# A decoder layer on one core: moving nine small pieces of matmul between the key tiles, and moving the mask copies behind the queries

## The chip, the cores and the metric

The kernel runs on one core of a Trainium2 chip. The metric is the device time of one execution in microseconds (us), less is better. Engines are named as in the profile: PE is the matrix engine (PEld its weight loads), ACT the scalar engine, DVE the vector engine, POOL the GpSimd engine, SP the engine that issues the DMAs here.

## The reference

One decoder layer over 32 batches of 56 query tokens with 128 features: causal self-attention with one head of 64, cross-attention with 16 heads of 8 over 1500 context tokens under a mask, and a feed-forward block with ternary weights. Each of the three parts gets a layer norm in front and a residual sum behind. The change is in the cross-attention:

```python
def xattn(query, ctx, mask, Wq, bq, Wk, bk, Wv, bv, Wo, bo):   # query [32,56,128], ctx [32,1500,128]
    Q, K, V = (heads(x @ W.T + b) for x, W, b in ((query, Wq, bq), (ctx, Wk, bk), (ctx, Wv, bv)))  # 16 heads of 8
    scores = einsum('bhqd,bhkd->bhqk', Q, K) / sqrt(8)
    scores = where(mask[:, None] == 0, -1e9, scores)
    return merge(einsum('bhqk,bhkd->bhqd', softmax(scores), V)) @ Wo.T + bo
x = x + attn(layernorm(x), w_qkv, w_out, b_out)               # causal
x = x + xattn(layernorm(x), ctx_1024, mask, ...)
x = x + ffn(layernorm(x), W_fc, ln_w, ln_b, W_proj)           # sign weights, exact gelu, norm between
```

## The kernel before

A prologue does the self-attention of all batches and the constants. Then 34 steps follow, one for each batch b from -2 to 31 (`run_steps`, L313): steps -2 to 1 are written out, steps 2 to 27 are a loop of 13 rounds with two steps each (u = 0 and u = 1), steps 28 to 31 are written out again. An epilogue does the feed-forward block.

A step b works on three batches at once. For batch b it computes scores, exponentials and weighted values. For batch b+1 it computes the values, brings the keys into their final layout through a scratch in memory, and prepares queries and mask. For batch b+2 it turns the context and computes the keys. The 1500 keys of a batch are 12 tiles of 125, and the step is written out over these tiles t = 0 to 11. Each engine has its own program in that order; semaphores join them, and no planner reorders anything. Within an engine everything is in order.

PE, in `step` (L805): at each tile t eight matmuls for the scores into half of the psS banks (L819); the same half was last read by the exponentials of tile t-2. Then `piece(s, t)` (L705), if the tile has one: a context third is turned (TURNED, L718), or a third of the keys is multiplied (KEYED, L727), or a third of the values (VALUED, L742). All nine pieces of a step go through the two banks of psA, so a piece waits until the one that used its bank before has been read out. At t = 1, 4, 7, 10 `weigh_run` (L761) follows with three tiles of weighted values (48 matmuls, L756); the run at t = 1 belongs to the tiles 9 to 11 of the batch before. At t = 2 one matmul (L844) spreads what DVE found in the mask (`some_d`), and at t = 7 of a u = 0 step four matmuls project the output (L773). At t = 8 a small matmul (L868) bounds the scores; from it DVE judges (`judged`) whether the batch needs its maxima subtracted.

```python
TURNED, KEYED, VALUED = {0: 0, 1: 1, 3: 2}, {4: 0, 5: 1, 6: 2}, {7: 0, 8: 1, 9: 2}
```

ACT: at each t the exponentials of the tile (L555), and behind them the piece's copy: the turned context (L563) or the upper half of the keys (L570).

DVE: at t = 0 `mask_of` (L1198) reads the mask of batch b+1, at t = 1 `sums`, at t = 3 `queries` (L1219, its last operation at L1236 raises qe_ready), at t = 4 to 6 the lower half of the keys (L1257) with its largest value (L1143), at t = 4 `divided` (L1172), at t = 7 to 9 the values are copied out of psA (L1269, raises v_ev).

POOL: eight copies of the finished mask rows into `stack` (L476). They wait for the mask rows and for the scores of the batch before.

SP, one queue: load of the context for batch b+3, two loads of the keys into `stack` (L398), mask load for batch b+2 (L370, L371), wait for qe_ready, store of the queries (L408), wait until it has landed, two loads of the queries (L412), store of the keys (L418).

Of the kernel before, what the change touches and what calls it, by code (L numbers as in the profile page):

```python
# [28 lines left out]
ACT = mybir.ActivationFunctionType  # L29
# [35 lines left out]
def decoder_layer(nc, x, ctx, mask, w_qkv, w_out, b_out, Wq, bq, Wk, bk, Wv, bv, Wo, bo,  # L65
# [33 lines left out]
    with es:  # L99
# [234 lines left out]
        FLAG_AT = 8  # L334


        TURNED, KEYED, VALUED = {0: 0, 1: 1, 3: 2}, {4: 0, 5: 1, 6: 2}, {7: 0, 8: 1, 9: 2}

        block = es.enter_context(nc.Block())

# [1 line left out]
        def _(sp):  # L342
# [30 lines left out]
            def step(s):  # L373
                b = s.b

                val = (lambda v: sp.snap(v)) if s.inside else (lambda v: v)
                n1, n2, n3 = val(b + 1), val(b + 2), val(b + 3)
                tr_free, sc_free = val(NJ * (b + 2)), val(KT * b)
                st_1, low_2 = val(16 * (s.half(1) + 1)), val(NJ * (b + 3))
                if s.has(0):  # L380
                    sp.wait_ge(calm_ready, n1)
                    with sp.If(is_calm(sp, s) == 0):

                        sp.wait_ge(nmax_ready, n1)
                        sp.dma_start(qs[CROW:CROW + 1, s.u, :, :], nmaxT[:, :]).then_inc(shift_ld, 16)
                    with sp.Else():
                        sp.sem_inc(shift_ld, 16)
                if s.has(3):

                    at_least(sp, tr_done, tr_free)  # L390
                    load_ctx(n3, s.par(3))
                if s.has(1):

                    at_least(sp, sc_done, sc_free)

                    sp.wait_ge(k_st[s.par(1)], st_1)
                    for h in range(2):
                        sp.dma_start(stack_rows(s.par(1), 2 * GR * h, 2 * GR * (h + 1)),  # L398
                                     khl_v[s.par(1)]).then_inc(stack_ld[s.par(1)], 16)
                if s.has(2) and s.has(1):  # L400

                    sp.wait_ge(mask_used, n2)
                    load_mask(n2)
                if s.has(1):


                    sp.wait_ge(qe_ready, n2)
                    sp.dma_start(qhl_st[s.par(1)], qhl[:, :, :, :].rearrange("d h t n -> d h (t n)")  # L408
                                 ).then_inc(q_st[s.par(1)], 16)
                    sp.wait_ge(q_st[s.par(1)], st_1)  # L410
                    for h in range(2):
                        sp.dma_start(qs[2 * GR * h:2 * GR * (h + 1), s.par(1), :, :], qhl_v[s.par(1), h]  # L412
                                     ).then_inc(qs_ld[s.par(1)], 16)
                if s.has(2):


                    sp.wait_ge(klo_ev, low_2)
                    sp.dma_start(khl_d[s.u], khl[:, :, :]).then_inc(k_st[s.u], 16)  # L418
# [12 lines left out]
        def _(pool):  # L431
# [36 lines left out]
            def step(s):  # L468

                if s.has(1):  # L470

                    pool.wait_ge(mb_ready, s.b + 2)
                    at_least(pool, sc_done, KT * s.b)
                    pool.sem_inc(rep_open, 1)
                    for g in range(G):
                        nc.gpsimd.tensor_copy(stack[CROW:ROWS, s.par(1), g * S2:(g + 1) * S2].bitcast(I32),  # L476
                                              mb[CROW:ROWS, :].bitcast(I32)).then_inc(rep_done, 1)
# [5 lines left out]
        def _(act):  # L483
# [54 lines left out]
            def step(s):  # L538
                b = s.b
                for t in range(KT):  # L540
                    if s is FIRST and t == 5:
                        std(4, NP // 2, NP)
                    if s is FIRST and t == 7:
                        queries_half(1)
                    if s is LAST and t == 3:

                        std(5, 0, NP - 1)
                    if s is LAST and t == KT - 1:
                        for n in range(2):
                            ffn_tokens(n)  # L550
                    if s.has(0):

                        act.wait_ge(sc_done, KT * b + t + 1)
                        at_least(act, pv_done, KT * b + t - 5)
                        nc.scalar.activation(  # L555
                            probs[:, t % 6, :].rearrange("p (h n) -> p h n", h=2),
                            psS[0:KP, 2 * (t % 2):2 * (t % 2) + 2, 0:G * GQ // 2], ACT.Exp).then_inc(exp_done, 1)
                    if s.has(2) and t in TURNED:
                        j = TURNED[t]

                        act.wait_ge(tr_done, NJ * (b + 2) + j + 1)
                        at_least(act, vp_done, NJ * (b + 1))
                        nc.scalar.copy(ctxT[:, s.u, j * JW:(j + 1) * JW], psA[:, j % 2, 0:JW]).then_inc(ctxT_ev, 1)  # L563
                    elif s.has(2) and t in KEYED:
                        j = KEYED[t]
                        act.wait_ge(kp_done, NJ * (b + 2) + j + 1)

                        if j == 0:
                            at_least(act, k_st[s.par(1)], 16 * (s.half(1) + 1))
                        nc.scalar.activation(khl[:, 0, j * JW:(j + 1) * JW], psA[:, (j + 1) % 2, 0:JW], ACT.Identity,  # L570
                                             bias=bk_c[:, :]).then_inc(khi_ev, 1)

            run_steps(act, step)
# [27 lines left out]
        def _(pe):  # L601
# [103 lines left out]
            def piece(s, t):  # L705

                b = s.b
                if t in TURNED and s.has(2):
                    j = TURNED[t]

                    if j == 0:
                        pe.wait_ge(ctx_ld[s.u], 32 * (s.half(2) + 1))
                        at_least(pe, klo_ev, NJ * (b + 2))
                        at_least(pe, v_ev, NJ * (b + 1))
                    if j == 2:
                        pe.wait_ge(ctxT_ev, NJ * (b + 2) + 1)
                    for n in range(TPB):
                        last = nc.tensor.transpose(psA[:, j % 2, n * KP:(n + 1) * KP], cin[:, s.u, TPB * j + n, :],  # L718
                                                   ident[0:KP, 0:KP])
                    last.then_inc(tr_done, 1)  # L720
                elif t in KEYED and s.has(2):
                    j = KEYED[t]

                    pe.wait_ge(ctxT_ev, NJ * (b + 2) + min(j + 2, NJ))
                    if j == 2:
                        pe.wait_ge(klo_ev, NJ * (b + 2) + 1)
                    nc.tensor.matmul(psA[:, (j + 1) % 2, 0:JW], wkT[:, :], ctxT[:, s.u, j * JW:(j + 1) * JW],  # L727
                                     start=True, stop=True).then_inc(kp_done, 1)
                elif t in VALUED and s.has(1):
                    j = VALUED[t]  # L730

                    if j < 2:
                        if s.has(2):
                            pe.wait_ge(klo_ev, NJ * (b + 2) + 2 + j)
                        else:
                            at_least(pe, klo_ev, NJ * (b + 2))
                            at_least(pe, v_ev, NJ * (b + 1))
                    else:
                        pe.wait_ge(v_ev, NJ * (b + 1) + 1)
                    for n in range(TPB):  # L740
                        k0 = (TPB * j + n) * KP
                        last = nc.tensor.matmul(psA[0:KP, j % 2, n * D:(n + 1) * D], ctxT[:, s.par(1), k0:k0 + KP],  # L742
                                                wvT[:, :], start=True, stop=True)
                    last.then_inc(vp_done, 1)

            def weigh(s, k, t):
# [3 lines left out]
                if t == 0:  # L750

                    at_least(pe, raw_ready, b)
                for a in range(2):
                    for j in range(4):
                        g = 4 * a + j
# [49 lines left out]
            def step(s):  # L805
                b = s.b
                if s.has(0):

                    pe.wait_ge(qs_ld[s.u], 32 * (s.half(0) + 1))

                    pe.wait_ge(v_ev, NJ * (b + 1))
                    pe.wait_ge(stack_ld[s.u], 32 * (s.half(0) + 1))
                    pe.wait_ge(rep_done, G * (b + 1))
                for t in range(KT):
# [41 lines left out]
                    if s is LAST and t == KT - 2:  # L856
                        for n in range(2):
                            ffn_tokens(n)
                    if t == 8 and s.has(2):
                        if s in WEIGHT_STEPS:  # L860
                            pe.wait_ge(tern_ev, WEIGHT_STEPS.index(s) + 2)

# [56 lines left out]
        def _(dve):  # L919
# [324 lines left out]
            def step(s):  # L1244
                b = s.b
                for t in range(KT):
# [6 lines left out]
                    if t in KEYED and s.has(2):  # L1253
                        j = KEYED[t]

                        dve.wait_ge(khi_ev, NJ * (b + 2) + j + 1)
                        nc.vector.scalar_tensor_tensor(khl[:, 1, j * JW:(j + 1) * JW], psA[:, (j + 1) % 2, 0:JW],  # L1257
                                                       bk_c[:, :], khl[:, 0, j * JW:(j + 1) * JW], ALU.add,
                                                       ALU.subtract).then_inc(klo_ev, 1)
                        largest(s, j)  # L1260
                    if t in VALUED and s.has(1):
                        j = VALUED[t]
                        if t == FLAG_AT:
# [4 lines left out]
                        dve.wait_ge(vp_done, NJ * (b + 1) + j + 1)  # L1268
                        nc.vector.tensor_copy(  # L1269
                            vt[:, s.par(1), TPB * j:TPB * (j + 1), :, 0:GR].rearrange("p t g r -> p (t g) r"),  # L1270
                            psA[0:KP, j % 2, :].rearrange("p (n r) -> p n r", r=GR)).then_inc(v_ev, 1)
                    if t == 4 and s.has(-1):
                        divided(s)
                    if t == 7 and s.u == 0 and s.has(-1):
                        residual(s)
                    if t == 8 and s.has(2):
                        judged(s)
                    if t == FLAG_AT and s.has(1):

# [107 lines left out]
```

## Time and profile before

The median of three runs is 755.52 us (753.49 to 757.81). The profiled execution took 754.43 us, its span is 752.4 us.

| engine | busy us of the span | share |
|---|---|---|
| PE | 679.3 | 90% |
| PEld | 531.1 | 71% |
| DVE | 561.7 | 75% |
| ACT | 503.8 | 67% |
| POOL | 219.1 | 29% |

The DMA queue that carries all transfers is busy for 68.3% of sixteen engines' span. The mean of one instruction is 688 ns for the copy of a value third (L1269), 732 ns for the lower half of a key third (L1257), 662 ns for its largest value (L1143), 685 ns for the upper half on ACT (L570); the reciprocal in `divided` (L1179) takes 852 to 854 ns in all its 32 calls. PE is at full clock (the row PEclk shows 9) from the eighth of forty slices on. Busy matmul time is modelled and the tail of one group overlaps the start of the next, so PE's waits are read better from starts in the timeline than from the busy share.

### The profile page before, as it was taken

The numbers are of one execution on the slowest core, as the hardware profiler recorded it, in microseconds if no ns is written. First come the engines' busy times: TensorE is split into PE (matmuls) and PEld (weight loads), VectorE is DVE, ScalarE is ACT, GpSimd is POOL, SyncE is SP. The second block draws the span as 40 slices with busy tenths as digits, with TensorE's granted clock in tenths as the row PEclk, the third lists the DMA queues.
The fourth block names the chain that finished last, engine by engine and source line by source line (L and its number), as shares of the span: only waits on it lengthen the run. The fifth ranks groups of instructions, "written<-read, shape, count | busy, mean of one in ns | idle before, by whom it ended". The sixth has DMA issues, their size and how long they took to land.

```text
span 752.4 us, 28375 instructions
## 1 busy us (share of the span) xinstructions
PE 679.3 (90%) x11182; PEld 531.1 (71%) x11183; DVE 561.7 (75%) x1257; ACT 503.8 (67%) x734; POOL 219.1 (29%) x280
## 2 busy tenths in 40 slices
PE   3886699999999999999999999999999999987877
PEld 1663477777777777777777777777777777776456
DVE  6678888777777777777877777777778777763653
ACT  1344467676767677777676777777767777757687
POOL 4102413333333333333333333333333333330000
PEclk9778889999999999999999999999999999999999
DMA  7104877878787878788888888888888888660001
GB/s 162 42 0 110 202 175 186 195 181 201 163 202 183 201 184 197 189 195 191 194 193 191 195 184 192 192 186 195 184 190 192 188 194 186 153 144 3 1 14 37
DMA packets 106725, 119.81 MB, mean 159 GB/s; under 512 B 31264, under 2 KB 84288, under 8 KB 106688
## 3 DMA queue, kind: packets, MB, share of 16 engines
q1 hardware_dynamic: 106688, 119.29, 68.3%
q8 instruction: 26, 0.43, 0.3%
q14 instruction: 11, 0.09, 0.0%
HBM read 90.11 MB, written 29.16 MB: 159 GB/s over the span
## 4 chain that ended last, share of the span: by engine, by line
PE 58%; ACT 16%; DVE 14%; issue 8%; POOL 1%; DMA 1%; ACTq 1%; DVEq 0%; SPq 0%; POOLq 0%
PE psV L756 17%; PE psS L819 15%; PE psA L742 12%; ACT probs L555 7%; DVE rec L1179 3%; DVE khl L1257 3%; PE psA L718 3%; ACT khl L570 3%; DVE kmax L1143 2%; ACT ctxT L563 2%; ACT stack L591 2%; PE psM L773 1%; PE psS L883 1%; DVE den L1176 1%; PE psS L909 1%
## 5 line engine op out<-in xcount | busy, mean ns | idle before, releaser
L555 ACT ACTIVATE probs<-psS 125x896 f32<-125x896 f32 x384 | 348.1, 921 | 179.9 <-PE psS L819 178.1
L476 POOL COPY stack<-mb 57x750 int32<-57x750 int32 x256 | 202.1, 844 | 397.1 <-PE psS L819 318.3
L819 PEld LDWEIGHTS psS<-qs,stack 121*128 121x128 bf16 x3072 | 170.3, 99 | 94.4 <-issue 57.9
L819 PE MATMUL psS<-qs,stack 121*128 121x112 bf16 x3072 | 212.0, 215 | 26.4 <-ACT probs L555 17.4
L756 PE MATMUL psV<-probs,vt 125*32 125x112 f32 x6144 | 174.9, 262 | 0.2 <-ACT probs L555 0.2
L756 PEld LDWEIGHTS psV<-probs,vt 125*32 125x32 f32 x6144 | 143.7, 110 | 35.3 <-ACT probs L555 27.9
L742 PE MATMUL psA<-wvT,ctxT 128*125 128x128 f32 x768 | 106.7, 282 | 8.1 <-DVE khl L1257 7.7
L727 PE MATMUL psA<-ctxT,wkT 128*128 128x500 f32 x192 | 102.7, 618 | 2.4 <-DVE khl L1257 2.4
L742 PEld LDWEIGHTS psA<-wvT,ctxT 128*125 128x125 f32 x768 | 91.3, 188 | 13.9 <-DVE khl L1257 13.4
L1269 DVE COPY vt<-psA 125x512 f32<-125x512 f32 x96 | 66.0, 688 | 25.0 <-PE psA L742 23.4
L1257 DVE SCALAR_TENSOR_TENSOR khl<-psA,bk_c,khl 128x500 bf16<-128x500 f32 x96 | 70.3, 732 | 10.0 <-ACT khl L570 8.5
L570 ACT ACTIVATE khl<-psA,bk_c 128x500 bf16<-128x500 f32 x96 | 65.8, 685 | 5.0 <-PE psA L727 5.0
L1166 DVE TENSOR_SCALAR even<-psV,head_of 128x112 f32<-128x112 f32 x32 | 10.7, 334 | 75.5 <-PE psV L756 75.5
L1143 DVE TENSOR_REDUCE kmax<-khl 128x1 f32<-128x500 bf16 x96 | 63.6, 662 | 0.0
L718 PE MATMUL psA<-ident,cin 125*128 125x125 f32 x384 | 58.9, 278 | 0.5 <-ACT ctxT L563 0.5
L1204 DVE TENSOR_SCALAR_CACHE_REDUCE m<-mask_in 57x1500 bf16<-57x1500 int32 x32 | 54.8, 1711 | 4.1 <-issue 3.4
L563 ACT COPY ctxT<-psA 128x500 f32<-128x500 f32 x96 | 56.0, 585 | 0.6 <-PE psA L718 0.5
L1227 DVE TENSOR_SCALAR qe<-qz,head_of 128x56 f32<-128x56 f32 x64 | 42.4, 705 | 1.1
L718 PEld LDWEIGHTS psA<-ident,cin 125*128 125x128 f32 x384 | 40.8, 143 | 1.4 <-ACT ctxT L563 1.0
L727 PEld LDWEIGHTS psA<-ctxT,wkT 128*128 128x128 f32 x192 | 29.2, 192 | 5.2 <-issue 4.0
L1179 DVE RECIPROCAL rec<-den 128x112 f32<-128x112 f32 x32 | 27.3, 853 | 1.1
L1236 DVE TENSOR_TENSOR qhl<-qe,qhl 128x224 bf16<-128x224 f32 x32 | 27.0, 845 | 1.1
(188 smaller groups left out, 517.3 us busy)
## 6 DMA issues: line engine op xcount, KB each, us to landing
stack<-khl_scratch SPq DMA_DIRECT2D x64, 750.0 KB, 8.7
khl_scratch<-khl SPq DMA_DIRECT2D x32, 750.0 KB, 3.9
cin<-in_ctx_dram SPq DMA_DIRECT2D x32, 672.0 KB
mask_in<-in_mask_BxSxS_ik_dram SPq DMA_DIRECT2D x32, 281.2 KB
qhl_scratch<-qhl SPq DMA_DIRECT2D x32, 112.0 KB, 4.9
qs<-qhl_scratch SPq DMA_DIRECT2D x64, 56.0 KB, 2.0
cin<-in_ctx_dram SPq DMA_DIRECT2D x32, 78.0 KB
mask_in<-in_mask_BxSxS_ik_dram SPq DMA_DIRECT2D x32, 46.9 KB
```

The source lines that it names most:

```text
L476: nc.gpsimd.tensor_copy(stack[CROW:ROWS, s.par(1), g * S2:(g + 1) * S2].bitcast(I32), mb[CROW:ROWS, :].bitcast(I32)).then_inc(rep_done, 1)
L555: nc.scalar.activation(probs[:, t % 6, :].rearrange("p (h n) -> p h n", h=2), psS[0:KP, 2 * (t % 2):2 * (t % 2) + 2, 0:G * GQ // 2], ACT.E ...
L563: nc.scalar.copy(ctxT[:, s.u, j * JW:(j + 1) * JW], psA[:, j % 2, 0:JW]).then_inc(ctxT_ev, 1)
L570: nc.scalar.activation(khl[:, 0, j * JW:(j + 1) * JW], psA[:, (j + 1) % 2, 0:JW], ACT.Identity, bias=bk_c[:, :]).then_inc(khi_ev, 1)
L718: last = nc.tensor.transpose(psA[:, j % 2, n * KP:(n + 1) * KP], cin[:, s.u, TPB * j + n, :], ident[0:KP, 0:KP])
L727: nc.tensor.matmul(psA[:, (j + 1) % 2, 0:JW], wkT[:, :], ctxT[:, s.u, j * JW:(j + 1) * JW], start=True, stop=True).then_inc(kp_done, 1)
L742: last = nc.tensor.matmul(psA[0:KP, j % 2, n * D:(n + 1) * D], ctxT[:, s.par(1), k0:k0 + KP], wvT[:, :], start=True, stop=True)
L756: last = nc.tensor.matmul(psV[32 * j:32 * j + 32, a * GQ:(a + 1) * GQ], vt[:, s.par(k), t, g, :], probs[:, t % 6, g * GQ:(g + 1) * GQ], st ...
L819: last = nc.tensor.matmul(psS[:, 2 * (t % 2) + g // 4, (g % 4) * GQ:(g % 4 + 1) * GQ], keys_of(s.u, g, t), qs[0:ROWS, s.u, g, :], start=Tr ...
L1143: nc.vector.tensor_reduce(kmax[:, j:j + 1], khl[:, 0, j * JW:(j + 1) * JW], AX.X, ALU.max, apply_absolute_value=True).then_inc(kmax_c, 1)
L1257: nc.vector.scalar_tensor_tensor(khl[:, 1, j * JW:(j + 1) * JW], psA[:, (j + 1) % 2, 0:JW], bk_c[:, :], khl[:, 0, j * JW:(j + 1) * JW], AL ...
L1269: nc.vector.tensor_copy(vt[:, s.par(1), TPB * j:TPB * (j + 1), :, 0:GR].rearrange("p t g r -> p (t g) r"), psA[0:KP, j % 2, :].rearrange(" ...
```

## The change

The nine pieces are put on other tiles. Two tiles of three now carry one, and of the four tiles that carry a run of weighted values only t = 1 keeps a piece. Since nine is odd, the bank of a piece alternates with the parity of the batch (`bank_of`), so that consecutive pieces always use different banks, also across steps. The waits on the banks follow: the first piece and the scores of a step wait for two value thirds of the step before and not for all three; the third is waited for by the second piece and by the first weighted tile. ACT copies the first two turned thirds together after the exponentials of tile 1. The bound of the scores and its judging move from t = 8 to t = 9. POOL's mask copies wait for qe_ready in addition. SP stores the queries first and issues the mask load behind that store.

```diff
-        TURNED, KEYED, VALUED = {0: 0, 1: 1, 3: 2}, {4: 0, 5: 1, 6: 2}, {7: 0, 8: 1, 9: 2}
+        TURNED, KEYED, VALUED = {0: 0, 1: 1, 2: 2}, {3: 0, 5: 1, 6: 2}, {8: 0, 9: 1, 11: 2}
+        COPIED = {1: (0, 1), 2: (2,)}
+        def bank_of(s, piece):
+            return psA[:, (s.u + piece) % 2, :]
...
+                if s.has(1):
+                    sp.wait_ge(qe_ready, n2)
+                    sp.dma_start(qhl_st[s.par(1)], qhl[:, :, :, :].rearrange("d h t n -> d h (t n)")
+                                 ).then_inc(q_st[s.par(1)], 16)
                 if s.has(2) and s.has(1):
                     sp.wait_ge(mask_used, n2)
                     load_mask(n2)
                 if s.has(1):
-                    sp.wait_ge(qe_ready, n2)
-                    sp.dma_start(qhl_st[s.par(1)], qhl[:, :, :, :].rearrange("d h t n -> d h (t n)")
-                                 ).then_inc(q_st[s.par(1)], 16)
                     sp.wait_ge(q_st[s.par(1)], st_1)
...
                     at_least(pool, sc_done, KT * s.b)
+                    pool.wait_ge(qe_ready, s.b + 2)
                     pool.sem_inc(rep_open, 1)
...
-                    if s.has(2) and t in TURNED:
-                        j = TURNED[t]
-                        act.wait_ge(tr_done, NJ * (b + 2) + j + 1)
-                        at_least(act, vp_done, NJ * (b + 1))
-                        nc.scalar.copy(ctxT[:, s.u, j * JW:(j + 1) * JW], psA[:, j % 2, 0:JW]).then_inc(ctxT_ev, 1)
+                    if s.has(2) and t in COPIED:
+                        for j in COPIED[t]:
+                            act.wait_ge(tr_done, NJ * (b + 2) + j + 1)
+                            at_least(act, vp_done, NJ * (b + 1))
+                            nc.scalar.copy(ctxT[:, s.u, j * JW:(j + 1) * JW], bank_of(s, j)[:, 0:JW]).then_inc(ctxT_ev, 1)
...
                         at_least(pe, klo_ev, NJ * (b + 2))
+                        at_least(pe, v_ev, NJ * b + 2)
+                    if j == 1:
                         at_least(pe, v_ev, NJ * (b + 1))
...
-                            at_least(pe, v_ev, NJ * (b + 1))
+                            at_least(pe, v_ev, NJ * b + 2 + j)
...
                 if t == 0:
                     at_least(pe, raw_ready, b)
+                    pe.wait_ge(v_ev, NJ * (b + 1))
...
-                    pe.wait_ge(v_ev, NJ * (b + 1))
+                    pe.wait_ge(v_ev, NJ * b + 2)
...
-                    if t == 8 and s.has(2):
+                    if t == 9 and s.has(2):
                         if s in WEIGHT_STEPS:
...
-                    if t == 8 and s.has(2):
+                    if t == 9 and s.has(2):
                         judged(s)
```

The key and value pieces read and write `bank_of(s, 3 + j)` and `bank_of(s, 6 + j)` in the same way.

## Rows read from the trace of the kernel before

**Rows 1.** Windows, one loop round: length, busy us (instructions) PE, PEld, DVE, ACT, POOL, clock, DMA share, GB/s.
```profile
320.40:358.36 37.96, 36.41 (x682) 29.07 (x674) 29.79 (x63) 27.25 (x37) 12.63 (x16) 1.00 0.83 191
```

**Rows 2.** Timeline of PE, one step: start us, length, line, operation, count, [idle before <-releaser].
```profile
303.27 0.60 PE L718 MATMUL psA<-ident,cin 125*128 125x125 f32 x4
304.05 0.57 PE L819 MATMUL psS<-qs,stack 121*128 121x112 bf16 x8 [0.18 <-ACT probs L555]
...
304.99 1.36 PE L756 MATMUL psV<-probs,vt 125*32 125x112 f32 x48
306.28 0.57 PE L819 MATMUL psS<-qs,stack 121*128 121x112 bf16 x8
...
307.10 0.60 PE L718 MATMUL psA<-ident,cin 125*128 125x125 f32 x4
307.93 0.57 PE L819 MATMUL psS<-qs,stack 121*128 121x112 bf16 x8 [0.23 <-ACT probs L555]
...
311.02 1.06 PE L727 MATMUL psA<-ctxT,wkT 128*128 128x500 f32 x2
311.93 0.56 PE L819 MATMUL psS<-qs,stack 121*128 121x112 bf16 x8
...
313.22 0.56 PE L819 MATMUL psS<-qs,stack 121*128 121x112 bf16 x8
313.99 1.14 PE L742 MATMUL psA<-wvT,ctxT 128*125 128x128 f32 x8 [0.21 <-DVE khl L1257]
...
318.32 1.10 PE L742 MATMUL psA<-wvT,ctxT 128*125 128x128 f32 x8
319.25 0.56 PE L819 MATMUL psS<-qs,stack 121*128 121x112 bf16 x8
...
321.03 0.57 PE L819 MATMUL psS<-qs,stack 121*128 121x112 bf16 x8
322.01 0.56 PE L819 MATMUL psS<-qs,stack 121*128 121x112 bf16 x8 [0.41 <-issue]
322.41 0.60 PE L718 MATMUL psA<-ident,cin 125*128 125x125 f32 x4
322.85 0.56 PE L819 MATMUL psS<-qs,stack 121*128 121x112 bf16 x8
```

**Rows 3.** Costliest groups, ACT: line, tiles, count, busy us, mean ns, idle before.
```profile
L555 ACT ACTIVATE probs<-psS 125x896 f32<-125x896 f32 x384 | 348.1, 921 | 179.9 <-PE psS L819 178.1
L563 ACT COPY ctxT<-psA 128x500 f32<-128x500 f32 x96 | 56.0, 585 | 0.6 <-PE psA L718 0.5
```

**Rows 4.** Timeline of DVE, the mask's reading and its result.
```profile
301.62 1.71 DVE L1204 TENSOR_SCALAR_CACHE_REDUCE m<-mask_in 57x1500 bf16<-57x1500 int32 x1
...
303.62 0.25 DVE L1212 TENSOR_SCALAR some_d<-ident,some 57x56 bf16<-57x56 f32 x1
```

**Rows 5.** Lines of the queries: ns min/median/max, first and last start, shapes.
```profile
L1227 DVE TENSOR_SCALAR qe<-qz,head_of x64: 252/839/910, 76.6 to 667.6; 128x56 f32<-128x56 f32 x64
L1236 DVE TENSOR_TENSOR qhl<-qe,qhl x32: 393/875/879, 78.8 to 669.3; 128x224 bf16<-128x224 f32 x32
```

**Rows 6.** Timelines of POOL and DVE in step 30; line L1184, ns min/median/max.
```profile
665.32 6.32 POOL L476 COPY stack<-mb 57x750 int32<-57x750 int32 x8 [13.35 <-PE psS L819]
...
670.45 0.85 DVE L1179 RECIPROCAL rec<-den 128x112 f32<-128x112 f32 x1
671.34 0.43 DVE L1184 TENSOR_TENSOR oT<-own,rec 128x112 f32<-128x112 f32 x1
...
L1184 DVE TENSOR_TENSOR oT<-own,rec x32: 274/274/434, 120.6 to 702.2; 128x112 f32<-128x112 f32 x32
```

**Rows 7.** DMA issues: count, KB each, median us from issue to landing.
```profile
stack<-khl_scratch SPq DMA_DIRECT2D x64, 750.0 KB, 8.7
khl_scratch<-khl SPq DMA_DIRECT2D x32, 750.0 KB, 3.9
qhl_scratch<-qhl SPq DMA_DIRECT2D x32, 112.0 KB, 4.9
```

More of the change, by code:

```diff
@@ L569, in step @@
                             at_least(act, k_st[s.par(1)], 16 * (s.half(1) + 1))
-                        nc.scalar.activation(khl[:, 0, j * JW:(j + 1) * JW], psA[:, (j + 1) % 2, 0:JW], ACT.Identity,
+                        nc.scalar.activation(khl[:, 0, j * JW:(j + 1) * JW], bank_of(s, 3 + j)[:, 0:JW], ACT.Identity,
                                              bias=bk_c[:, :]).then_inc(khi_ev, 1)
@@ L717, in piece @@
                     for n in range(TPB):
-                        last = nc.tensor.transpose(psA[:, j % 2, n * KP:(n + 1) * KP], cin[:, s.u, TPB * j + n, :],
+                        last = nc.tensor.transpose(bank_of(s, j)[:, n * KP:(n + 1) * KP], cin[:, s.u, TPB * j + n, :],
                                                    ident[0:KP, 0:KP])
@@ L726, in piece @@
                         pe.wait_ge(klo_ev, NJ * (b + 2) + 1)
-                    nc.tensor.matmul(psA[:, (j + 1) % 2, 0:JW], wkT[:, :], ctxT[:, s.u, j * JW:(j + 1) * JW],
+                    nc.tensor.matmul(bank_of(s, 3 + j)[:, 0:JW], wkT[:, :], ctxT[:, s.u, j * JW:(j + 1) * JW],
                                      start=True, stop=True).then_inc(kp_done, 1)
@@ L741, in piece @@
                         k0 = (TPB * j + n) * KP
-                        last = nc.tensor.matmul(psA[0:KP, j % 2, n * D:(n + 1) * D], ctxT[:, s.par(1), k0:k0 + KP],
+                        last = nc.tensor.matmul(bank_of(s, 6 + j)[0:KP, n * D:(n + 1) * D], ctxT[:, s.par(1), k0:k0 + KP],
                                                 wvT[:, :], start=True, stop=True)
@@ L1256, in step @@
                         dve.wait_ge(khi_ev, NJ * (b + 2) + j + 1)
-                        nc.vector.scalar_tensor_tensor(khl[:, 1, j * JW:(j + 1) * JW], psA[:, (j + 1) % 2, 0:JW],
+                        nc.vector.scalar_tensor_tensor(khl[:, 1, j * JW:(j + 1) * JW], bank_of(s, 3 + j)[:, 0:JW],
                                                        bk_c[:, :], khl[:, 0, j * JW:(j + 1) * JW], ALU.add,
@@ L1270, in step @@
                             vt[:, s.par(1), TPB * j:TPB * (j + 1), :, 0:GR].rearrange("p t g r -> p (t g) r"),
-                            psA[0:KP, j % 2, :].rearrange("p (n r) -> p n r", r=GR)).then_inc(v_ev, 1)
+                            bank_of(s, 6 + j)[0:KP, :].rearrange("p (n r) -> p n r", r=GR)).then_inc(v_ev, 1)
                     if t == 4 and s.has(-1):
```

## The prediction

> **What bounds the kernel now.** I read the engine shares first: PE 90%, DVE 75%, ACT 67%, POOL 29%, DMA 68.3%. Nothing is full, so the question is what the loop waits for. The windows view of one round (two steps) is 37.96 us long, at full clock, with PE busy for 36.41, DVE 29.79, ACT 27.25 and the DMA engines for 0.83 [rows 1]. PE is the nearest to its limit, and as tails of groups overlap in the busy count, the rest of its idle time is better found from start to start in PE's timeline.
>
> Where nothing is waited for, the reader sees the plain intervals [rows 2]: scores to the next piece 0.40 (322.01 to 322.41), a turned third to the next scores 0.44 (322.41 to 322.85), a key third 0.91, a value third 0.93, three weighted tiles 1.29. Against these, one step shows these stretches [rows 2]:
> - 303.27 to 304.05, 0.78 in place of 0.44: scores of tile 1 wait for the last exponentials of the batch before. 0.34 lost; only in the step that does not begin with the loop's jump.
> - 307.10 to 307.93, 0.83 in place of 0.44: scores of tile 4 wait for the exponentials of tile 2. 0.39 lost, in both steps.
> - 313.22 to 313.99, 0.77 in place of 0.40: the first value third waits for its bank, which DVE's second key third still reads. 0.37 lost, in both steps.
> - 321.03 to 322.01, 0.98 in place of 0.40: the jump of the loop, 0.58 lost once a round ("issue").
>
> Sum of a round: 0.34 + 2 x 0.39 + 2 x 0.37 + 0.58 = 2.44 us. PE's own work is 37.96 - 2.44 = 35.5 a round, 17.76 a step. That is the floor, as the change leaves PE's instructions as they are.
>
> **The pieces' places.** I lay PE's step out again with these intervals, 0 being the scores of tile 0: turned third 0 at 0.40, scores 1 at 0.84, turned third 1 at 1.24, weighted run 1.8, scores 2 at 3.07, turned third 2 at 3.47, the mask's matmul (L844) 3.9, scores 3 at 3.95, key 0 at 4.35, scores 4 at 5.26, run 5.75, scores 5 at 7.04, key 1 at 7.44, scores 6 at 8.35, key 2 at 8.75, scores 7 at 9.66, run 10.15, scores 8 at 11.44, value 0 at 11.84, scores 9 at 12.77, value 1 at 13.17, scores 10 at 14.3, run 14.8, scores 11 at 16.1, value 2 at 16.5, next step at 17.4 (plus half the output projection, about 0.3 a step).
>
> Now who could be late. ACT: exponentials 0.92, copies 0.585 [rows 3]; the tile is ready 0.57 after its scores start [rows 2]. Exponentials 0 run 0.6 to 1.52, 1 to 2.44, turned copies 0 and 1 to 3.03 and 3.61, exponentials 2 from 3.67 (their scores end at 3.64) to 4.59, copy 2 to 5.18. Turned third 2 needs copy 0: 0.44 to spare. Key 0 needs copy 1: 0.7. Scores 4 need exponentials 2: 0.67, where 0.39 was lost. ACT then goes on without a gap through two more key copies (0.685 each) to exponentials 6 at 10.25, and scores 8 need these at 11.44. The last exponentials end about 0.2 into the next step, whose scores 1 start at 0.84: the 0.34 goes, because a value third now stands between scores 11 and scores 0.
>
> DVE: value 2 runs 16.5 to 17.6, its copy (0.69) ends 0.9 into the next step; turned third 1 needs that at 1.24, 0.3 to spare. Only then does the mask's reading begin, and its result comes 301.62 to 303.87, 2.25 later [rows 4]: 3.2, and PE wants it at 3.9. These are the thinnest covers; if one goes, PE stands for the difference. The queries follow, then key 0's lower half (0.73) and largest value (0.66), `divided` (1.5), keys 1 and 2. In the layout the value thirds need the lower halves of keys 1 and 2 at 11.84 and 13.17; DVE has them at about 10.9 and 12.3. So the 0.37 goes too.
>
> **POOL's wait.** The three query operations that read nothing but SBUF (L1227 twice, L1236 once) take 839 and 875 ns in the median, 252 and 393 at the least [rows 5]; they lie under POOL's eight copies, 6.32 long [rows 6]. Put behind qe_ready, the copies no longer meet them: 2 x 0.59 + 0.48 = 1.65 a step comes off DVE's chain (0 to 1.65), which is no gain of its own in the loop, as DVE is not last there. The copies run from about 6.1 to 12.4; the next scores need them at 17.4, 5 to spare. What is queued behind the waiting POOL is nothing else. The price is that they now lie beside the keys and `divided`. Step 30 shows that meeting: with POOL copying from 665.32 to 671.64 the reciprocal takes its 0.85 as always, the product behind it 0.43 in place of 0.27 [rows 6]. So I add between 0.16 and 0.6 (what L1227 gained) to `divided` and take 0.5; this is in the 10.9 above and leaves 0.9 for value 0.
>
> The Trainium skill (SBUF — State Buffer, Who interferes with whom) says that a vector instruction with two SBUF inputs is blocked by a GpSimd instruction that reads SBUF, and that a reduction never is. By that rule the product alone is delayed, and the largest values (L1143) are safe, which the rows above show for the reciprocal but not for L1143. By it the sum below would stay as it is.
>
> **SP's queue.** The store of the queries (4.9 from issue to landing [rows 7]) passes the mask load, which is now issued about 6.5 into the step and needed 18.4 after the same point; the stack load in front takes 8.7 from its own start [rows 7]. Between nothing and a few us of wait are possible, I take nothing. Behind the store's landing come the query loads and the store of the keys (3.9), then the next stack load. The ring of dependences is 3.9 + 8.7 + some 1.7 for the store behind the stack load + 1.0 issue = 15.3 us, under 17.8. Not bound, with 2.4 to spare.
>
> **Banks by parity, relaxed waits, L868 and `judged` one tile later.** No instruction is added. The waits that PE gains (v_ev at turned third 1 and at the first weighted tile, t = 4) are met as laid out. I take 0; the only bound is the 0.3 cover above.
>
> **The sum.** The jump's 0.58 stays, as the only row of it has scores in front of it; with a value third in front it might hide wholly (13 x 0.58 = 7.5 us lower). So a round loses 2.44 - 0.58 = 1.86. Thirteen rounds: 24.2. Steps 0, 1, 28 and 29 hold the same places twice over: 3.7. At the start, steps -1 and 0 hang on DVE and the queries; of 2 x 1.65 I take half, 1.6 (0 to 3.3). Together 29.5 off the profiled execution's 754.4 (span 752.4 plus 2.0 around it): 724.9. The median of the runs is 1.1 above that execution, inside their scatter, so I forecast 725 us.
>
> **Rivals.**
> 1. The DVE chain across the step's border comes late. Value 2 now stands last, and the mask's reading behind it. For it: the cover is 0.3 and 0.7 us, less than one vector instruction, and a loop's jump on DVE lies in the same place. Against it: the score intervals leave three weighted tiles in between. If PE stands for 0.5 a step at turned third 1 or the mask's matmul, 30 x 0.5 = 15 us come back: 740.
> 2. The change only moves the wait: exponentials and scores are handed over in two halves of psS, and ACT, which in this layout runs without a gap from tile 2 to tile 7, is late at another tile. For it: 179.9 us of ACT's idle time is in front of the exponentials, waiting for PE [rows 3], so the two pace each other. Against it: a cover of 0.67 at the tightest of those tiles. With all gains given back but the start's, 753.
> 3. Slower: the ring through memory becomes the bound. Its place is the store of the keys, the stack load behind it and the store of the queries behind both, in one queue; DMA is at 0.83 and would go to 0.83 x 37.96 / 36.1 = 0.87 [rows 1]. For it: the mask load now falls between the query store and the query loads. The ring decides from 18.98 a step, that is when its parts are 3.7 over the medians; if they came 4.4 over, 19.7 x 30 steps against 18.98 give +22: 776. Against it: the transfers have 2.4 in hand, and less mask load is in front of the queries.
>
> **Chances.** Forecast 0.64 (its own range 716 to 733, by the jump hidden and by the start's and the covers' bounds), rival 1 0.20 (733 to 748), rival 2 0.08 (748 to 757), rival 3 0.08 (over 757). The range for 8 in 10 reaches from 715 to 746. A run of this kernel can tell about 0.5%, 3.8 us, from no change; faster than that 0.86, within it 0.06, slower 0.08.
>
> **What would show it.** In PE's timeline after: starts from scores 3 to scores 4 without a wait for ACT, value thirds without a wait for DVE, a round of about 36.1 us (before 37.96). In DVE's lines the queries at 0.25 and 0.39, the product of `divided` at up to 0.9. POOL's copies starting some 6 us into the step. The forecast is wrong if PE waits for DVE at the turned third 1 or at L844, or if the scores of tile 0 wait for a DMA or for POOL.

## The result, and the profile after

The median of six runs is 715.58 us (713.23 to 721.7), against 754.5 (753.35 to 757.81) for six runs of the kernel before: a ratio of 0.949, with an interval of 0.9445 to 0.9533. The profiled execution took 713.23 us, its span is 711.2; the execution before took 754.43, so the two that are compared here lie 41.2 us apart. The forecast was 725 with a range from 715 to 746. The result lies at the low edge of that range, 0.4 below the 716 at which the forecast's own part of it began, and the gain is about 10 us larger than the sum had it: 38.9 between the medians, where the sum had 29.5. The profiled execution after is the fastest of its six, 2.4 below their median, so a row of it flatters the change a little.

Page of the kernel after, busy time by engine (part 1) and the chain that ended last by engine (part 4):

```profile
PE 663.9 (93%) x11182; PEld 535.0 (75%) x11183; DVE 516.8 (73%) x1257; ACT 506.1 (71%) x734; POOL 214.4 (30%) x280
...
PE 85%; ACT 7%; DVE 4%; issue 2%; POOL 1%; DMA 1%; SPq 0%; DVEq 0%; ACTq 0%; POOLq 0%
```

The chain of the kernel before ran through PE for 58% of the span, ACT for 16%, DVE for 14%, and 8% of it was "issue". Now 85% of it is PE: what is left is mostly PE's own work. The same is seen in the windows of one round (columns as in [rows 1]):

```profile
321.94:357.43 35.49, 35.48 (x672) 29.34 (x670) 26.94 (x62) 27.41 (x37) 12.35 (x16) 1.00 0.85 205
```

A round takes 35.49 us in place of 37.96, and PE is busy for 35.48 of it. The starts show the same more strictly. PE's timeline of one step, which answers [rows 2]:

```profile
302.92 1.10 PE L754 MATMUL psA<-wvT,ctxT 128*125 128x128 f32 x8
304.02 0.56 PE L832 MATMUL psS<-qs,stack 121*128 121x112 bf16 x8
304.42 0.60 PE L730 MATMUL psA<-ident,cin 125*128 125x125 f32 x4
304.86 0.56 PE L832 MATMUL psS<-qs,stack 121*128 121x112 bf16 x8
...
307.48 0.60 PE L730 MATMUL psA<-ident,cin 125*128 125x125 f32 x4
307.92 0.19 PE L857 MATMUL psM<-some_d,ones_b 128*128 128x56 bf16 x1
307.95 0.56 PE L832 MATMUL psS<-qs,stack 121*128 121x112 bf16 x8
308.34 1.06 PE L739 MATMUL psA<-ctxT,wkT 128*128 128x500 f32 x2
309.25 0.56 PE L832 MATMUL psS<-qs,stack 121*128 121x112 bf16 x8
...
315.93 0.56 PE L832 MATMUL psS<-qs,stack 121*128 121x112 bf16 x8
316.32 1.10 PE L754 MATMUL psA<-wvT,ctxT 128*125 128x128 f32 x8
...
321.00 1.10 PE L754 MATMUL psA<-wvT,ctxT 128*125 128x128 f32 x8
321.94 0.56 PE L832 MATMUL psS<-qs,stack 121*128 121x112 bf16 x8
```

No line of the step carries a wait in brackets. Turned third to scores is 0.44 everywhere (304.42 to 304.86), the first value third starts 0.39 after its scores (315.93 to 316.32), and the step's last value third is followed by scores 0 after 0.94 (321.00) or, where the loop jumps, 1.10 (302.92). Summed from start to start over one round, by kind of work, in us:

| what starts the interval | before | after |
|---|---|---|
| 6 turned thirds | 3.95 | 2.82 |
| 6 key thirds | 5.60 | 5.40 |
| 6 value thirds | 6.05 | 5.96 |
| 8 weighted runs | 10.32 | 10.30 |
| 24 scores | 11.19 | 10.14 |
| the rest | 0.85 | 0.87 |
| round | 37.96 | 35.49 |

The other engines, in the lines that answer [rows 4 to 6]: DVE's timeline, then the lines of the queries and of the product in `divided` (ns least, median, most), then POOL's copies.

```profile
307.09 0.25 DVE L1225 TENSOR_SCALAR some_d<-ident,some 57x56 bf16<-57x56 f32 x1
...
313.10 0.28 DVE L1197 TENSOR_TENSOR oT<-own,rec 128x112 f32<-128x112 f32 x1
...
L1240 DVE TENSOR_SCALAR qe<-qz,head_of x64: 244/249/253, 77.3 to 627.9; 128x56 f32<-128x56 f32 x64
...
L1249 DVE TENSOR_TENSOR qhl<-qe,qhl x32: 391/393/395, 78.0 to 628.5; 128x224 bf16<-128x224 f32 x32
...
L1197 DVE TENSOR_TENSOR oT<-own,rec x32: 274/406/893, 117.3 to 660.7; 128x112 f32<-128x112 f32 x32
...
310.16 6.18 POOL L486 COPY stack<-mb 57x750 int32<-57x750 int32 x8 [11.64 <-DVE qhl L1249]
```

The queries fell to 249 and 393 ns in the median, and no call is over 395. The product went from 274 to 406 in the median, but two kinds are mixed there: in the steady loop it takes 0.28 in one step of a round and 0.89 in the other. The mask's result (307.09 + 0.25) is there 0.58 before PE's matmul on it (307.92). SP's side, which answers [rows 7] (DMA issues, SP's waits: us in all, times, longest, and SP's timeline of one step):

```profile
stack<-khl_scratch SPq DMA_DIRECT2D x64, 750.0 KB, 8.3
khl_scratch<-khl SPq DMA_DIRECT2D x32, 750.0 KB, 3.7
...
qhl_scratch<-qhl SPq DMA_DIRECT2D x32, 112.0 KB, 4.1
...
SPq L421 <- DMA qhl_scratch<-qhl: 86.8, 32, 3.7
...
SPq L427 <- DVE khl L1270: 70.8, 24, 49.8
...
196.72 0.81 SPq L406 DMA_DIRECT2D stack<-khl_scratch  x2
...
203.58 0.39 SPq L412 DMA_DIRECT2D qhl_scratch<-qhl  x1
...
207.69 0.82 SPq L421 DMA_DIRECT2D qs<-qhl_scratch  x2
```

SP waits for its own query store for 86.8 us in all, and in 24 steps it is early at the store of the keys and waits for DVE there (one of these waits, at the start, is 49.8 long, the other 23 are 21 together): the ring through memory, that is the chain of transfers from one store of the keys to the next, has time in hand.

**Where the 41.2 us came from.** The output projection (L786, L773 before) runs once a round, so its starts divide both executions alike. Up to the first one 5.59 us are saved (143.28 to 137.69). The first round after it takes 35.75 in place of 40.10 (4.35 saved), eleven rounds take 35.49 in place of 37.96 (2.47 each, 27.2), the next 35.32 in place of 37.56 (2.24); the end of the loop and what follows saves 1.8.

### The profile page after: what moved, and what is told of

It is laid out like the page before. It is cut to its first block, busy times and chain, and to the rows that moved or that the text cites. A ratio compares the mean times of both kernels' runs of the same rounds, so it can differ in the third digit from the quotient of the medians.

```text
span 711.2 us, 28407 instructions
## 1 busy us (share of the span) xinstructions
PE 663.9 (93%) x11182; PEld 535.0 (75%) x11183; DVE 516.8 (73%) x1257; ACT 506.1 (71%) x734; POOL 214.4 (30%) x280
## 3 DMA queue, kind: packets, MB, share of 16 engines
q1 hardware_dynamic: 106688, 119.29, 70.3%
## 4 chain that ended last, share of the span: by engine, by line
PE 85%; ACT 7%; DVE 4%; issue 2%; POOL 1%; DMA 1%; SPq 0%; DVEq 0%; ACTq 0%; POOLq 0%
PE psS L832 23%; PE psV L769 23%; PE psA L739 12%; PE psA L754 11%; PE psA L730 6%; ACT probs L565 2%; ACT stack L601 2%; PE psM L786 1%; PE psS L896 1%; PE psS L922 1%; ACT probs L534 1%; DMA bo_r<-in_L_xattn_bo_dram 1%; DVE stat L1334 1%; PE psM L881 1%; DVE m L1217 0%
## 5 line engine op out<-in xcount | busy, mean ns | idle before, releaser
L486 POOL COPY stack<-mb 57x750 int32<-57x750 int32 x256 | 197.5, 825 | 365.6 <-PE psS L832 196.3
L832 PEld LDWEIGHTS psS<-qs,stack 121*128 121x128 bf16 x3072 | 175.2, 99 | 80.2 <-issue 62.4
L832 PE MATMUL psS<-qs,stack 121*128 121x112 bf16 x3072 | 216.9, 214 | 5.6 <-ACT probs L565 4.4
L1156 DVE TENSOR_REDUCE kmax<-khl 128x1 f32<-128x500 bf16 x96 | 63.4, 661 | 0.0
L573 ACT COPY ctxT<-psA 128x500 f32<-128x500 f32 x96 | 51.8, 578 | 0.6 <-PE psA L730 0.5
L601 ACT ACTIVATE stack<-psA,lnb_c,lnw_c 128x112 f32<-128x112 f32 x64 | 22.4, 449 | 1.7 <-PE psA L911 1.7
L922 PE MATMUL psS<-wprT,stack 128*112 128x128 f32 x128 | 17.9, 283 | 4.2 <-ACT stack L601 4.2
```

Of the source, the lines that this page charges most:

```text
L832: last = nc.tensor.matmul(psS[:, 2 * (t % 2) + g // 4, (g % 4) * GQ:(g % 4 + 1) * GQ], keys_of(s.u, g, t), qs[0:ROWS, s.u, g, :], start=Tr ...
L1156: nc.vector.tensor_reduce(kmax[:, j:j + 1], khl[:, 0, j * JW:(j + 1) * JW], AX.X, ALU.max, apply_absolute_value=True).then_inc(kmax_c, 1)
```

## The experiments

The theory (A): the waits on PE's path that [rows 2] show, and they alone, make the loop shorter; POOL's wait and SP's order only matter at the start. The rivals: the faster queries are what shortens the loop (B, in later expectations D), and the ring through memory, which SP's order keeps short, is what the loop would hang on next (C). Eight kernels were run; times are medians, with the ratio against the kernel before on the same chip.

### The pieces' places alone

The kernel after, with POOL's wait taken out and SP's old order put back.

```diff
+                if s.has(2) and s.has(1):
+                    sp.wait_ge(mask_used, n2)
+                    load_mask(n2)
                 if s.has(1):
                     sp.wait_ge(qe_ready, n2)
...
-                if s.has(2) and s.has(1):
-                    sp.wait_ge(mask_used, n2)
-                    load_mask(n2)
...
-                    pool.wait_ge(qe_ready, s.b + 2)
```

> The changed kernel with only the pieces' places, banks and their waits; POOL's copies again do not wait for qe_ready and SP again loads the mask ahead of the query store. Theory A (the gain is PE's: four waits a round and the loop's jump go because the pieces stand elsewhere): the loop round stays within 0.3 us of 35.5, the queries take 3.3 us again on DVE but the key third 2 on PE still finds its bank free or waits up to 0.2; 715 to 722 us (ratio to before 0.948 to 0.957), the start some 1 us later. Theory B (much of the gain is DVE's, from the 1.65 us that the queries lose): 733 us or more.

Measured: 737.5 us (733.9 to 742.3), ratio 0.976 (0.968 to 0.984). The second to fourth of its rounds take 35.50, 35.44 and 35.49, as after; then they grow, 35.77, 36.18, 36.91, and stay between 36.6 and 37.2. So the new places do give a round of 35.5, but something that needs several steps to run out makes it longer again. SP's timeline (start, length, line, DMA) shows what SP does in a late step:

```profile
317.54 0.81 SPq L406 DMA_DIRECT2D stack<-khl_scratch  x2
318.53 0.51 SPq L378 DMA_DIRECT2D mask_in<-in_mask_BxSxS_ik_dram  x1
319.22 0.29 SPq L379 DMA_DIRECT2D mask_in<-in_mask_BxSxS_ik_dram  x1
322.68 0.40 SPq L416 DMA_DIRECT2D qhl_scratch<-qhl  x1
331.00 0.83 SPq L420 DMA_DIRECT2D qs<-qhl_scratch  x2
```

The query store is issued at 322.68, and SP gets past its landing only at 331.00, 8.3 later, where the kernel before has a median of 4.9 [rows 7] (the median of this run is 7.3). Theory A missed here, and the time lies where B had it. Whether for B's reason, the next experiments show.

### The two queue edits alone

The kernel before, with POOL's wait and SP's new order and nothing else.

```diff
                 if s.has(1):
                     sp.wait_ge(qe_ready, n2)
...
+                if s.has(2) and s.has(1):
+                    sp.wait_ge(mask_used, n2)
+                    load_mask(n2)
...
+                    pool.wait_ge(qe_ready, s.b + 2)
```

> The kernel before with only POOL's wait for qe_ready and SP's new order. Theory A: no gain in the loop; POOL's copies now lie on divided, whose product is held up by 0.3 to 0.6, so the lower half of key third 1 is later by that much and value third 0 on PE, which already waits 0.37 for it, waits 0.7 to 1.0: 757 to 775 us, the start some 1.5 us earlier. Theory B: 735 us or less.

Measured: 750.35 us (750.03 to 752.29), ratio 0.994 (0.991 to 0.997), outside what either theory gave. The windows of a round:

```profile
301.00:339.02 38.02, 36.42 (x674) 29.07 (x673) 26.06 (x62) 27.25 (x37) 12.34 (x16) 1.00 0.82 193
```

DVE lost 3.7 us of work in a round (29.79 [rows 1] to 26.06), and the round is as long as before, 38.02. That settles B: faster queries alone give nothing to the loop. Nor did the longer wait of theory A come: the first value third loses 0.39 in one step of a round and 0.49 in the other (before 0.37 and 0.46), and the product in `divided`, though it lies beside POOL's copies, takes 0.29 to 0.31 in the steady rounds. The 4 us are at its ends: the first projection comes 2.3 earlier than before, the first round takes 38.18 in place of 40.10, and the last but one 34.92 in place of 36.96.

### The last value third back on tile 10

```diff
-        TURNED, KEYED, VALUED = ..., {8: 0, 9: 1, 11: 2}
+        TURNED, KEYED, VALUED = ..., {8: 0, 9: 1, 10: 2}
```

> The changed kernel with value third 2 back from tile 11 to tile 10, which carries a weighted run. Theory A: nothing stands between the scores of tile 11 and those of tile 0, so the round shows 0.98 again at the loop's jump (now 0.57) and 0.34 again in front of scores 1 of the other step: round 36.2 to 36.3, that is 10 us in the loop, and 2 to 4 us more where code is reached for the first time (steps 2 to 4, step 28): 725 to 730 us. Rival (the jump is hidden by all of PE's work in front of it, wherever the piece stands): 716 to 720.

Measured: 727.3 us, ratio 0.962 (0.955 to 0.968); the rounds take 36.23 to 36.29. PE's timeline at the two step borders of a round:

```profile
308.45 0.57 PE L832 MATMUL psS<-qs,stack 121*128 121x112 bf16 x8
309.43 0.56 PE L832 MATMUL psS<-qs,stack 121*128 121x112 bf16 x8 [0.41 <-issue]
...
327.84 0.61 PE L730 MATMUL psA<-ident,cin 125*128 125x125 f32 x4
328.52 0.57 PE L832 MATMUL psS<-qs,stack 121*128 121x112 bf16 x8
```

With scores in front of the jump it takes its 0.98 again (308.45 to 309.43), as in [rows 2]. At the other border, turned third to scores 1 is 0.68 in place of 0.44 (327.84 to 328.52): 0.24 of the 0.34 is back. So one edit, value third 2 on the last tile, is worth 0.41 + 0.24 = 0.65 by these rows and 36.26 - 35.49 = 0.77 by the rounds.

### The third turned piece back on tile 3

```diff
-        TURNED, KEYED, ... = {0: 0, 1: 1, 2: 2}, {3: 0, 5: 1, 6: 2}, ...
+        TURNED, KEYED, ... = {0: 0, 1: 1, 3: 2}, {4: 0, 5: 1, 6: 2}, ...
-        COPIED = {1: (0, 1), 2: (2,)}
+        COPIED = {1: (0, 1), 3: (2,)}
```

> The changed kernel with turned third 2 back on tile 3 and key third 0 back on tile 4 (a weighted tile). Theory A: the scores of tile 4 wait 0.39 for the exponentials of tile 2 again, in every step: round 36.3, 30 x 0.39 = 12 us more than the changed kernel: 725 to 730 us. Rival (that wait moves to another tile and ACT paces the stretch either way): 715 to 719.

Measured: 729.7 us (724.6 to 732.2), ratio 0.964 (0.956 to 0.973); the rounds take 36.24, that is 0.75 more than after. PE's timeline at this tile:

```profile
312.79 0.60 PE L730 MATMUL psA<-ident,cin 125*128 125x125 f32 x4
313.59 0.57 PE L832 MATMUL psS<-qs,stack 121*128 121x112 bf16 x8 [0.20 <-ACT probs L565]
```

0.80 in place of 0.44: the wait of [rows 2] for the exponentials of tile 2 is back, 0.36 in this step and 0.39 in the other, which makes the 0.75 a round. ACT does the same work in both layouts. Where the piece stands decides.

### The first value third back on tile 7

The bound's flag goes one tile later here, so that it does not meet the piece.

```diff
-        FLAG_AT = 8
+        FLAG_AT = 9
-        TURNED, KEYED, VALUED = ..., {8: 0, 9: 1, 11: 2}
+        TURNED, KEYED, VALUED = ..., {7: 0, 9: 1, 11: 2}
```

> The changed kernel with value third 0 back on tile 7, a weighted tile (and with it the query row's clearing and the flag's reading on tile 9). Theory A: value third 0 stands 1.8 us earlier, about when DVE has finished the lower half of key third 1; it waits 0.2 to 0.6 a step for it: round 35.9 to 36.7, 718 to 732 us. Rival (with the shorter queries the bank is free in time even there, so this move was not needed): 713 to 717 us.

Measured: 724.3 us, ratio 0.960 (0.952 to 0.969); the rounds take 36.2. PE's timeline:

```profile
302.72 0.56 PE L832 MATMUL psS<-qs,stack 121*128 121x112 bf16 x8
303.69 1.14 PE L754 MATMUL psA<-wvT,ctxT 128*125 128x128 f32 x8 [0.41 <-DVE khl L1270]
```

0.97 from scores to value third in place of 0.40: PE waits for DVE's lower half of a key third. In the other step of the round it is 0.46. The queries are fast in this kernel and PE waits all the same, so this wait is taken away by the move to tile 8, not by POOL's wait. The two steps lose 0.57 and 0.06, 0.63 of the 0.71 that the round is longer; before, the same wait took 0.37 and 0.46.

### The kernel after without POOL's wait

```diff
-                    pool.wait_ge(qe_ready, s.b + 2)
```

> The changed kernel without POOL's wait for qe_ready; SP's new order stays. Theory C (the places alone fell to 737 because the ring key store, stack load, mask load, query store, query loads, key store through one DMA queue needs some 18.5 us a step with the mask load in front of the query store, and SP's new order takes 3 us out of it): the queries are 1.6 us slower again on DVE, but their store still reaches the queue before the stack load has left it, so the loop round stays at 35.5: 715 to 723 us, ratio to before 0.948 to 0.958. Theory D (DVE's shorter queries are what was missing): 730 us or more.

Measured: 717.0 us (716.2 to 724.9), ratio 0.953 (0.942 to 0.963). That cannot be told from the kernel after, and it speaks against D: here the queries are slow again. The steady rounds are 35.45 to 35.50; the profiled execution is 3.3 us longer, and 3.7 lie ahead of the steady rounds (first projection at 139.91 in place of 137.69, first round 37.21 in place of 35.75).

### The kernel after with SP's old order

```diff
+                if s.has(2) and s.has(1):
+                    sp.wait_ge(mask_used, n2)
+                    load_mask(n2)
                 if s.has(1):
                     sp.wait_ge(qe_ready, n2)
...
-                if s.has(2) and s.has(1):
-                    sp.wait_ge(mask_used, n2)
-                    load_mask(n2)
```

> The changed kernel with SP's old order (mask load ahead of the query store); POOL's wait stays. Theory C: the ring needs 18.5 us a step again; after some steps at 17.6 to 17.9 the scores of tile 0 wait for the query loads and steps are 18 to 19 us long: 730 to 739 us. Theory D: 714 to 721 us.

Measured: 732.2 us (731.2 to 735.9), ratio 0.970 (0.962 to 0.978). After a first round of 38.7, three rounds of 35.49, then 35.77, 36.95, and so on up to 37.2. On the chain that ended last DMA has 15% (after 1%). This is the picture of the places alone, with the queries fast. The views, in this order: SP's timeline over one turn of the ring, PE's timeline at the step border, the DMA issues, SP's waits.

```profile
328.61 0.38 SPq L426 DMA_DIRECT2D khl_scratch<-khl  x1
...
332.62 0.81 SPq L406 DMA_DIRECT2D stack<-khl_scratch  x2
333.62 0.34 SPq L378 DMA_DIRECT2D mask_in<-in_mask_BxSxS_ik_dram  x1
334.14 0.30 SPq L379 DMA_DIRECT2D mask_in<-in_mask_BxSxS_ik_dram  x1
336.13 0.40 SPq L416 DMA_DIRECT2D qhl_scratch<-qhl  x1
345.75 0.83 SPq L420 DMA_DIRECT2D qs<-qhl_scratch  x2
346.69 0.38 SPq L426 DMA_DIRECT2D khl_scratch<-khl  x1
...
330.46 0.57 PE L831 MATMUL psS<-qs,stack 121*128 121x112 bf16 x8 [0.72 <-DMA qs<-qhl_scratch]
...
qhl_scratch<-qhl SPq DMA_DIRECT2D x32, 112.0 KB, 9.2
...
SPq L420 <- DMA qhl_scratch<-qhl: 257.1, 32, 9.9
```

Key store to key store is 18.08 us in this turn: 4.01 from the key store to the stack load, 13.13 from there until the query store has landed, 0.94 to the next key store. The turns differ; the six from 181.38 to 291.62, before PE waits for them, take 18.37 each. That is longer than the 17.75 that PE needs for a step. The query store takes 9.2 in the median, SP waits for it for 257.1 us in all (86.8 after), and at the step border PE's scores wait for the query loads. The loop starts with a lead and loses it at 18.37 - 17.75 = 0.62 a step: from the issue of the query loads to the scores that need them there are 6.9 us in an early step (180.44 to 187.33), 4.2 four steps later (254.10 to 258.32), 3.1 after two more (290.68 to 293.81) and 2.8 from then on (327.67 to 330.46), of which a load's own way takes 2.0 in the median. That is why the first rounds show nothing.

### A small mask, in the old order

The places alone, once more, but of the mask only 16 of 1500 columns are loaded in each step, so that the output rests on a partly stale mask. SP's waits and the order of the issues are as in the first experiment.

```diff
-                    load_mask(n2)
+                    sp.dma_start(mask_in[MROW:MROW + QSPLIT, 0:16], mask[n2, 0:QSPLIT, 0:16]).then_inc(mask_ld, 16)
+                    sp.dma_start(mask_in[MROW + QSPLIT:ROWS, 0:16], mask[n2, QSPLIT:S, 0:16]).then_inc(mask_ld, 16)
```

> The kernel with the places alone (old order on SP, no wait of POOL), but in the steps only the first 16 of the mask's 1500 columns are loaded, so the output is that of a partly stale mask. Theory C: without the mask's 328 KB in front the query store lands some 2 to 3 us earlier, the ring is under 17.7 and the round 35.5 to 35.9: 715 to 723 us. Rival (it is SP's wait for the mask to be read, in front of the query store, that makes the ring long, not the bytes): 730 us or more. Theory D: 735 us.

Measured: 721.4 us, ratio 0.957 (0.949 to 0.965), and rounds of 35.44 to 35.50 to the end of the loop. DMA issues:

```profile
stack<-khl_scratch SPq DMA_DIRECT2D x64, 750.0 KB, 8.9
...
qhl_scratch<-qhl SPq DMA_DIRECT2D x32, 112.0 KB, 2.8
...
mask_in<-in_mask_BxSxS_ik_dram SPq DMA_DIRECT2D x31, 3.0 KB
```

The store lands in 2.8 us, against 7.3 in the places alone, with the stack load as slow as ever (8.9 and 8.8). What lengthens the ring in the old order is thus the mask's 328 KB in front of the query store, not SP's wait for the mask buffer, which this kernel keeps (74.6 us of it in all).

## Why the prediction was right, and where it was not

**PE's path: right.** The four waits taken from starts (0.34, 0.39, 0.37 and the jump) are the ones that went; no line of the step after has a wait. Putting single pieces back brought the waits back: 0.36 and 0.39 at tile 3, 0.57 and 0.06 at tile 7, 0.24 of 0.34 at the step border. That is theory A for the loop, and it also answers rivals 1 and 2: DVE's chain across the border kept 0.58 to 0.72 at the mask's matmul in the steady loop, and ACT is late nowhere in the steady loop.

**The jump: the step that was mis-sized.** The sum kept 0.58 a round, on the ground that its only row has scores in front of it, and named a jump that is wholly hidden as the bound. Behind a value third it is 1.10 - 0.93 = 0.17, and the experiment on tile 10 brings 0.98 back. So 13 x 0.41 = 5.3 us were missing.

**PE's own work: 0.2 lower than the floor of 35.5.** The round of 35.49 still holds 0.17 of the jump, so PE's own work in it is 35.3. The floor's premise, that PE's instructions stay as they are, holds, but their order is part of what they take. Half of the 0.2 is a reading: the first value third loses 0.37 in one step of a round, as the prediction has it, but 0.46 in the other. That step before (0.86 from scores to value third):

```profile
332.01 0.56 PE L819 MATMUL psS<-qs,stack 121*128 121x112 bf16 x8
332.87 1.14 PE L742 MATMUL psA<-wvT,ctxT 128*125 128x128 f32 x8 [0.30 <-DVE khl L1257]
333.94 1.36 PE L756 MATMUL psV<-probs,vt 125*32 125x112 f32 x48
```

The other half is order. Nine of the twelve tiles carry a piece in both kernels, but before three pieces of a step stand ahead of a weighted run (t = 1, 4, 7), after only one. A key third takes 1.00 ahead of a run and 0.90 ahead of scores, a value third 1.07 (332.87 to 333.94) and 0.93. Against that, six scores a round are now ahead of a run in place of two, and these take 0.49 in place of 0.40. That is 2 x 0.10 + 2 x 0.14 - 4 x 0.09 = 0.12 a round, and with the 0.09 of the wait 0.2. It is read from the intervals and was not tested alone. 13 x 0.2 = 2.6.

**Start and end: low by 4.** The first round saves 4.35, 1.9 beyond a normal one, and up to the first projection 5.6 is saved where the sum had 3.5 (its 1.6, and half of the 3.7 for the outer steps). PE's first turned third starts anywhere from 59.35 to 63.06 in the profiles of these kernels, so the way to the first projection is better counted from there: 83.75 before, 82.98 with the places alone, 80.95 with the queue edits alone, 78.34 after. The first rounds are 40.10, 38.52, 38.19 and 35.75. So a good part belongs to the queries' way to PE, which the sum priced as DVE time alone. How it divides between the two edits stays open: the first rounds with a piece put back (37.07, 37.32 and 36.31, both queue edits in place) fit no simple sum, and the granted clock of the first 100 us is 0.81 before and 0.83 after. With the jump's 5.3 and the 2.6, these about 4 make up what lies between the forecast's 29.5 and the 41.2.

**SP's queue: the step that failed.** "I take nothing", and a ring of 15.3 us with 2.4 in hand. For the new order, for which it was reckoned, the ring held: from the stack load until the query store has landed the prediction had 8.7 + 1.7 = 10.4, and the kernel after shows 11.0 and 9.9 in two neighbouring steps (196.72 to 207.69, 214.82 to 224.73). What the prediction never added up is the ring of the old order at the new period. There the mask load lies in that stretch, which measured 13.1 in the turn shown, and the ring takes 18.4 in place of PE's 17.75. With it SP's edit is worth 732.2 - 715.6 = 17 us in this kernel (16 by the ratios), and nothing that shows in a round of the old loop, where PE's 18.98 a step was longer than the ring. That the forecast held is in part luck: its sum gives the loop's gain to the places, so that without the 1.6 of the start they alone would come to 726.5, and they took 737.5. The edit that it priced at nothing made up for that.

Rival 3 had the right mechanism in the wrong kernel: it is what the places alone run into, and the edit that it was held against is the one that prevents it. "For it: the mask load now falls between the query store and the query loads" had the sign wrong; there the query loads land in 2.0 us in the median, as before.

The Trainium skill (DMA: Bandwidth & Descriptors, Queues, rings and completion order) says that each DMA engine takes the descriptors of one queue in ring order. These runs agree: the same store, in the same queue, takes 7.3 us behind a whole mask and 2.8 behind a small one, and, with the queries fast, 9.2 behind the mask and 4.1 ahead of it.

**POOL's wait: right in the loop.** "No gain of its own in the loop" is what the kernel without it shows, and what the queue edits alone show with 3.7 us less DVE work in an equally long round. The 1.65 a step is 1.87 by that run's DVE column (3.73 / 2): the sum had left out the cast between the three operations (L1234, 806 ns in the median before, 277 after). The product in `divided` was taken 0.5 longer; in the steady loop it is 0.6 longer in one step of a round and as fast as before in the other (893 and 274 ns at the ends). POOL's copies lie beside it in both. In the slow one it starts just after a copy has begun (product 330.92, copy 330.86 to 331.69), in the fast one just ahead of the next (product 313.10, copy 313.18). PE's value thirds do not feel it.

By the rule cited in the prediction (SBUF — State Buffer, Who interferes with whom, of the Trainium skill) the largest values should be safe beside POOL's copies. The trace after shows that for them too: line L1156 lies inside the copies in this step (311.22, copies 310.16 to 316.34) and has 655 to 666 ns in all its 96 calls, while the product, with two SBUF inputs, goes up to 893. Two such inputs are not what it takes in every case: the cast and L1227, with one tensor to read, took 806 and 839 ns in the median beside the copies before, 277 and 249 away from them.

**The parts do not add.** The places alone give 17 us, the queue edits alone 4, both together 39. An edit that takes time out of PE's step shortens the period that every ring has to meet, and the edit on SP pays only then.

## What to carry to other kernels

When a change shortens the period of a loop, add up every ring of dependences through memory again at the new period, issue by issue in queue order: here a small store that others wait for took 9.2 us behind a mask load and 4.1 ahead of it. Put the loop's jump behind a long group of matmuls and not behind short scores. And test the edits of a change apart as well as together, over enough steps: a ring that is 0.6 us a step too long does not show until its lead is used up.

## What the runs showed of the hardware

- A product with two inputs in SBUF takes 0.28 or 0.89 us beside POOL's copies, 0.89 where it starts just after one of them has begun.
- A jump of the loop costs PE 0.58 us behind eight short score matmuls and 0.17 behind a value third that takes 0.93 itself.
- A query store of 112 KB takes 2.8 to 9.2 us to land in the median, by what still lies in front of it in the one queue.
- With DMA busy for 0.85 of a round, the ring through memory was still not what the loop waited for; with SP's old order it was, at 70.1% of the queue's time over the span against 70.3%. The share does not tell the two apart, the waits of SP do (257.1 us for the query store against 86.8).
